# Issue order of the row-maximum matmuls in an attention kernel: second head first, and one single ahead of the second half's scores

## The chip, the cores and the metric

The kernel runs on one core of a Trainium2 chip. The metric is the device time of one execution in microseconds (us); lower is better. Five engines appear: TensorE (PE in the profile, PEld for its weight loads), VectorE (DVE), ScalarE (ACT), GpSimd (POOL) and the engine that issues the DMAs (SP).

## What is computed

For z of 4 x 1024 tokens of width 128 the reference computes, with xn the layer norm of z, an attention branch and a mixture of experts on the same xn, and joins them:

```python
s = attention(xn)            # 16 heads of width 8, softmax over 1024 keys, projection, plus its own input
g = silu(experts(xn))        # 8 experts, 128 -> 512 -> 128, the best 2 weighted by a softmax
return z + s * g
```

Inside the attention the part that matters is

```python
scores = einsum('bhqd,bhkd->bhqk', q, k) * scale
attn   = softmax(scores, axis=-1)        # needs each query's maximum over the 1024 keys
msa    = einsum('bhqk,bhkd->bhqd', attn, v)
```

## The kernel before

The program has two stages. The first (up to about 490 us) normalises, projects q, k and v, runs the experts and, beside them, finds the row maxima of the first nine and a half head pairs. The second is the attention loop, which the change touches.

**The loop.** Two heads make a head pair; there are 32 head pairs (`PAIRS`), and each has eight blocks of 128 keys (`KT`), so 256 blocks n = 8p + kt. In a block, for each half of the 1024 queries, TensorE computes the scores of both heads (`scores`, L993): two matmuls of 51 rows, head 0 in rows 0 to 50 of the array and head 1 in rows 64 to 114. Here the two halves are called scores A and scores B. ScalarE turns each half into exponentials (L844), 128 x 1024 at a time. Two blocks later TensorE multiplies the exponentials with the values (`pv`, L1014, four matmuls that the records show as eight). There are two score banks, so scores A or B wait until the exponential two halves back is done (`P >= s - 1`, L987).

**The maxima.** The negative row maxima must be subtracted inside the scores, so they are found ahead, for a later head pair, by extra matmuls (`max_scores`, L971) into other banks, and reductions on VectorE. Blocks 2 to 241 each hold three of them (`TRIO`): a duo (units 3k and 3k+1, banks 5 and 6) that VectorE reduces in one instruction (L1245, 128 x 1024), and a single (unit 3k+2, bank 7), reduced by L1249 (128 x 512). Unit numbers run over query tile, key half and head, with head 1 before head 0. Because a trio has three units, the duo is issued as head 1, head 0 in even blocks and as head 0, head 1 in odd ones; the single is head 1 in even blocks and head 0 in odd ones.

**Order of one block on TensorE:** scores A, duo, scores B, single, `pv` of the block before the last. VectorE's order: duo's reduction, now and then a small transposition (`max_turn`) or a reciprocal (`head_rden`, blocks with kt = 6), single's reduction; before the duo's reduction, now and then `half_min`. A duo waits until the previous duo is reduced, a single until the previous single is reduced (semaphore `R`, L966 to L969). ScalarE, after the second half of each block with kt = 1, copies out the finished head pair (`o_copy`, L835).

**SP's queue** during the loop: loads of the score operands (`sp_score_rows`), of the maxima's operands (`sp_max_rows`, which waits until the max matmuls of the head pair two earlier are done, semaphore `M`, L475), stores of head outputs and of denominators (`sp_heads`), and the way of the reciprocals (`sp_rden_out`, `sp_rden_in`).

Of the kernel before, what the change touches and what calls it, by code (L numbers as in the profile page):

```python
# [52 lines left out]
def attention_and_experts(nc, x, ln_w, ln_b, w_qkv, b_qkv, w_proj, b_proj, w1, b1, w2, b2, w_r, b_r, out):  # L53
    B, N, D = x.shape
    E, _, HID = w1.shape
    H = 16
    DH = D // H
# [4 lines left out]
    KT = N // P  # L62
# [29 lines left out]
    with ExitStack() as ctx:  # L92
# [3 lines left out]
        def sem(name):  # L96
            return ctx.enter_context(nc.semaphore(name))
# [81 lines left out]
        EARLY_PAIRS = 9  # L179
        EARLY = EARLY_PAIRS * 4 * NT + 2 * NT  # L180
        BLOCKS = PAIRS * KT
        MAX_FROM = 2
        TRIO = 3

        ALL_SINGLES = [m + (hh,) for m in MAXES for hh in (1, 0)]
        SINGLES = ALL_SINGLES[EARLY:]

        def block_units(n):

            first = TRIO * (n - MAX_FROM)  # L190
            if first < 0:
                return (), ()
            at = [min(len(SINGLES), first + k) for k in (0, 2, 3)]
            return range(at[0], at[1]), range(at[1], at[2])

        def done_block(p):

            return MAX_FROM + (4 * NT * (p + 1) - EARLY - 1) // TRIO

        min_at = {done_block(p) + 1: p for p in range(EARLY_PAIRS, PAIRS)}  # L200
        turn_at = {done_block(p) + 3: p for p in range(EARLY_PAIRS, PAIRS)}

        def mx_at(u):

            p, t, c, hh = SINGLES[u]
            return ((p % MXR) * 2 + c) * 2 * NT + hh * NT + t

        def max_bank(u):

            if u % TRIO == TRIO - 1:  # L210
                return bank[7]
            beside = u + 1 if u % TRIO == 0 else u - 1
            return bank[6 if beside < len(SINGLES) and mx_at(u) > mx_at(beside) else 5]
# [8 lines left out]
        def maxes_of(p):  # L222

            return (p + 1) * 4 * NT
# [23 lines left out]
        def S(name):  # L248

            if name not in sems:  # L250
                sems[name] = sem("s_" + name)
            return sems[name]
# [160 lines left out]
        def sp_rows(sp, p, q_to, k_to, name):  # L413

            b, slot = p // PB, p % 2
            for hh in range(2):
                h = 2 * (p % PB) + hh
                rows = slice(HALF * hh, HALF * hh + QROWS)
                for t, to in ((q_dram, q_to[rows, slot, :]),
                              (k_dram, k_to[rows, slot, hh, :] if k_to is k_m else k_to[rows, slot, :])):  # L420
                    rows_of = t[b].rearrange("(h d) s t -> h (d s) t", d=DH)[h]
                    sp.dma_start(to, rows_of).then_inc(S(f"{name}{slot}"), 16)
# [49 lines left out]
        def sp_max_rows(sp, p):  # L472

            if p > 1:
                sp.wait_ge(S("M"), maxes_of(p - 2))  # L475
            sp_rows(sp, p, q_m, k_m, "mst")

        def sp_score_rows(sp, p):
# [6 lines left out]
        def _(sp):  # L485
# [31 lines left out]
            for g in range(1, NG):  # L517
                if g + 1 < NG:
                    sp_load_x(sp, g + 1)
                sp_store_w(sp, g)  # L520
                sp_store_qk(sp, g)
                if g == 1:
                    sp.wait_ge(S("ones"), 1)
                    sp.wait_ge(S("max_zero"), 6)
                    sp.wait_ge(S("qp_st"), 2 * QP_ST)
                    for p in range(2):
                        sp_max_rows(sp, p)
                for p in {2: [2], 4: [5], 6: [8]}.get(g, []):
                    sp_max_rows(sp, p)
                spread_w(g)  # L530
                for p in {2: [3], 3: [4], 4: [6], 5: [7], 6: [9]}.get(g, []):
                    sp_max_rows(sp, p)
                for p in {2: [0], 3: [1], 4: [2, 3], 5: [4], 6: [5, 6], 7: [7]}.get(g, []):
                    sp_store_max(sp, p)
# [321 lines left out]
        def _(pe):  # L856
# [103 lines left out]
            def max_scores(u):  # L960

                p, t, c, hh = SINGLES[u]
                if (t, c, hh) == (0, 0, 1):
                    pe.wait_ge(S(f"mst{p % 2}"), 64 * (p // 2 + 1))
                if u == 0:
                    pe.wait_ge(S("R"), EARLY)  # L966
                    pe.wait_ge(S("vd"), NG)
                elif u >= TRIO and u % TRIO != 1:
                    pe.wait_ge(S("R"), EARLY + u - (1 if u % TRIO == 0 else 2))  # L969
                rows = slice(HALF * hh, HALF * hh + QROWS)  # L970
                pe.matmul(max_bank(u)[:, :], q_m[rows, p % 2, t * P:(t + 1) * P],  # L971
                          k_m[rows, p % 2, hh, c * TG:(c + 1) * TG], start=True, stop=True).then_inc(S("M"), 1)
# [8 lines left out]
            def scores(s, singles):  # L981

                n, a = divmod(s, 2)
                p, kt = divmod(n, KT)
                slot = p % 2
                if s > 1:
                    pe.wait_ge(S("P"), s - 1)  # L987
                if (kt, a) == (0, 0):
                    pe.wait_ge(S(f"st{slot}"), 64 * (p // 2 + 1))
                    pe.wait_ge(S(f"m_ld{slot}"), 32 * (p // 2 + 1))  # L990
                for hh in range(2):
                    rows = slice(HALF * hh, HALF * hh + SROWS)
                    i = pe.matmul(scores_bank[s % 2][:, hh * TG:(hh + 1) * TG], k_s[rows, slot, kt * P:(kt + 1) * P],  # L993
                                  q_s[rows, slot, a * TG:(a + 1) * TG], start=True, stop=True)
                i.then_inc(S("S"), 1)
                for u in singles:
                    max_scores(u)

            def pv(n):

                p, kt = divmod(n, KT)
                b = p // PB
                pe.wait_ge(S("P"), 2 * n + 2)
                if n == 0:
                    pe.wait_ge(S("v_ones"), 1)
                if kt == 0:
                    if p > 0:
                        pe.wait_ge(S("oe"), p)
                    else:
                        pe.wait_ge(S("o_zero"), 1)  # L1010
                for hh in range(2):
                    for a in range(2):
                        at = VC * (2 * hh + a)
                        i = pe.matmul(o_bank[at:at + VR, :], v_sb[:, b * KT + kt, 2 * (p % PB) + hh, :],  # L1014
                                      p_sb[:, n % PR, a, hh, :], start=(kt == 0), stop=(kt == KT - 1),
                                      skip_group_check=True)
                i.then_inc(S("PV"), 1)
# [49 lines left out]
            for n in range(BLOCKS):  # L1067
                p, kt = divmod(n, KT)
                halves = block_units(n)
                at = 2 * (n - ENDS_FROM)  # L1070
                scores(2 * n, halves[0])
                for step in ends.get(at, []):
                    step()
                if n == 0:
                    pe.wait_ge(S("stt"), NG * E)
                scores(2 * n + 1, halves[1])
                if n > 1:
                    pv(n - 2)
                for step in ends.get(at + 1, []):
                    step()  # L1080
# [320 lines left out]
```

## Time and profile before

| | value |
|---|---|
| median of 3 runs | 1038.07 us (1037.95 to 1039.21) |
| the profiled execution | 1036.06 us, span from first to last instruction 1034.3 us |
| TensorE's granted clock over the span | 0.998 |
| PE / DVE / ACT / POOL busy | 1004.9 / 842.5 / 860.0 / 350.7 us |
| exponentials, L844 | 512 of 1031 ns |
| duo reductions, L1245 | 240 of 1226 ns |
| single reductions, L1249 | 240 of 671 ns |
| score matmuls, L993 | 1024 of 385 ns |
| max matmuls, L971 | 720 of 378 ns |

Matmuls overlap in the records, so start-to-start times are what counts on TensorE. A row of the timeline gives the start, the time it takes, the engine, the line, what is written and read, how many instructions are merged in it, and in brackets the idle time before it with what ended it.

### The profile page before, as it was taken

To read this page: it belongs to the slowest core of one execution; us is meant where nothing else is said; L and a number is where in the kernel's file an instruction comes from. 1 tells how busy PE (TensorE), PEld (TensorE's weight loads), DVE (VectorE), ACT (ScalarE), POOL (GpSimd) and SP (SyncE) were. 2 spreads that over 40 slices of the span, in tenths; PEclk is the share of its full clock that TensorE was granted. 3 is DMA by queue.
4 is the path that set the end of the run, shared out by engine and by line. 5 is a ranking of instruction groups with operands and counts; after the bars stand their busy time and mean duration, and the time that the engine had idled before them with its cause. 6 is when DMAs were issued, how large, how long until landed. Compare 5 with 4: busy or idle time off the path is not lost.

```text
span 1034.3 us, 17005 instructions
## 1 busy us (share of the span) xinstructions
PE 1004.9 (97%) x5833; PEld 441.6 (43%) x5865; DVE 842.5 (81%) x1283; ACT 860.0 (83%) x1168; POOL 350.7 (34%) x432
## 2 busy tenths in 40 slices
PE   6999999999999999999999999999999999999997
PEld 4676666666666666667222222222222222222222
DVE  4767878778887887785798999989999999999943
ACT  7877667676767667667999999999999999999985
POOL 5795666656575665746100010001000001000010
PEclk9999999999999999999999999999999999999999
DMA  6432322415132241412421222122221222212103
GB/s 196 132 113 63 103 56 58 102 31 144 31 101 60 58 117 31 116 35 69 116 58 43 58 56 57 47 55 54 57 59 42 58 55 52 63 45 58 29 22 87
DMA packets 102955, 72.11 MB, mean 70 GB/s; under 512 B 25737, under 2 KB 87878, under 8 KB 102870
## 3 DMA queue, kind: packets, MB, share of 16 engines
q1 hardware_dynamic: 102870, 71.04, 26.4%
q8 instruction: 46, 0.75, 0.3%
q14 instruction: 39, 0.32, 0.1%
HBM read 53.12 MB, written 15.59 MB: 66 GB/s over the span
## 4 chain that ended last, share of the span: by engine, by line
PE 72%; ACT 18%; issue 3%; DVE 3%; POOL 0%; another core or an unknown queue 0%; ACTq 0%; DVEq 0%; POOLq 0%
ACT p_ring L844 17%; PE psum L1014 15%; PE psum L993 10%; PE psum L957 6%; PE psum L971 6%; PE psum L919 5%; PE psum L921 5%; PE psum L920 5%; PE psum L935 5%; PE psum L943 4%; PE psum L940 4%; PE psum L941 4%; DVE neg_max_half L1275 1%; PE psum L1042 1%; DVE ffn_t L1221 1%
## 5 line engine op out<-in xcount | busy, mean ns | idle before, releaser
L844 ACT ACTIVATE p_ring<-psum 128x1024 f32<-128x1024 f32 x512 | 494.3, 1031 | 22.9 <-PE psum L993 14.6
L1245 DVE TENSOR_REDUCE neg_max_half<-psum 128x2 f32<-128x1024 f32 x240 | 294.2, 1226 | 46.6 <-PE psum L971 36.3
L1014 PE MATMUL psum<-p_ring,v_sb 128*9 128x512 f32 x2048 | 267.6, 594 | 0.2 <-ACT o_sb L835 0.2
L1275 DVE TENSOR_REDUCE neg_max_half<-psum 128x1 f32<-128x512 f32 x304 | 199.9, 684 | 76.1 <-PE psum L957 61.4
L801 ACT ACTIVATE h_hi<-psum,cols 128x512 fp32r<-128x512 f32 x192 | 132.4, 690 | 115.1 <-PE psum L921 114.3
L659 POOL TENSOR_TENSOR h_lo<-h_split,h_hi 128x512 fp32r<-128x512 f32 x128 | 166.1, 1300 | 153.3 <-ACT h_split L804 153.0
L993 PE MATMUL psum<-q_stack,k_stack 51*128 51x512 bf16 x1024 | 198.4, 385 | 6.8 <-ACT p_ring L844 6.0
L971 PE MATMUL psum<-k_max_stack,q_max_stack 48*128 48x512 bf16 x720 | 182.3, 378 | 0.0
L993 PEld LDWEIGHTS psum<-q_stack,k_stack 51*128 51x128 bf16 x1024 | 49.1, 92 | 311.7 <-ACT p_ring L844 300.6
L1249 DVE TENSOR_REDUCE neg_max_half<-psum 128x1 f32<-128x512 f32 x240 | 161.1, 671 | 0.0
L613 POOL CAST neg_max_parts<-neg_max_rest 128x16 bf16<-128x16 f32 x32 | 6.5, 203 | 452.7 <-DVE neg_max_rest L1258 452.5
L919 PE MATMUL psum<-xn_t_hi,w_lo 128*128 128x512 f32 x256 | 144.3, 564 | 0.4 <-ACT h_split L804 0.4
L804 ACT ACTIVATE h_split<-psum,cols 128x512 f32<-128x512 f32 x192 | 131.6, 685 | 0.0
L920 PE MATMUL psum<-xn_t_hi,w_hi 128*128 128x512 f32 x256 | 101.4, 396 | 0.0
L921 PE MATMUL psum<-xn_t_lo,w_hi 128*128 128x512 f32 x256 | 101.4, 396 | 0.0
L957 PE MATMUL psum<-k_max_stack,q_max_stack 128*128 128x512 bf16 x272 | 93.3, 385 | 2.6 <-DVE neg_max_half L1275 1.6
L943 PE MATMUL psum<-h_lo,w_hi 128*128 128x512 f32 x192 | 76.1, 396 | 2.6 <-POOL h_lo L659 1.5
L940 PE MATMUL psum<-h_hi,w_lo 128*128 128x512 f32 x192 | 75.6, 394 | 0.0
L941 PE MATMUL psum<-h_hi,w_hi 128*128 128x512 f32 x192 | 74.8, 390 | 0.0
L650 POOL TENSOR_TENSOR acc<-acc,prod 128x512 f32<-128x512 f32 x48 | 64.4, 1342 | 11.7 <-DVE prod L1210 11.7
L1014 PEld LDWEIGHTS psum<-p_ring,v_sb 128*9 128x9 f32 x2048 | 31.3, 88 | 83.2 <-issue 81.1
L935 PE MATMUL psum<-h_full,w_full 128*128 128x512 f32 x128 | 65.3, 592 | 0.0
(117 smaller groups left out, 964.0 us busy)
## 6 DMA issues: line engine op xcount, KB each, us to landing
expert_w_bc<-expert_w_dram SPq DMA_DIRECT2D x64, 256.0 KB, 4.8
k_rows_dram<-qk_parts SPq DMA_DIRECT2D x24, 256.0 KB, 2.8
q_max_stack<-q_rows_dram SPq DMA_DIRECT2D x64, 96.0 KB, 2.5
k_max_stack<-k_rows_dram SPq DMA_DIRECT2D x64, 96.0 KB, 2.5
q_stack<-q_rows_dram SPq DMA_DIRECT2D x64, 96.0 KB, 2.5
k_stack<-k_rows_dram SPq DMA_DIRECT2D x64, 96.0 KB, 2.5
q_rows_dram<-qk_parts SPq DMA_DIRECT2D x8, 384.0 KB, 2.6
xz<-in_L_attn_z_dram SPq DMA_DIRECT2D x8, 256.0 KB, 4.8
```

The costliest lines, as they stand in the source:

```text
L659: pool.tensor_tensor(hl[:, (g * HS + j) % HR, :], h32[:, (g * HS + j) % FR, :], hh[:, (g * HS + j) % HR, :].bitcast(F32), ALU.subtract)\
L844: act.activation(p_sb[:, n % PR, a, :, :].rearrange("p h t -> p (h t)"), scores_bank[s % 2], ACT.Exp, scale=SCALE).then_inc(S("P"), 1)
L919: pe.matmul(o, w1l[:, e, ws], G(xh, g), start=True, stop=False)
L920: pe.matmul(o, w1h[:, e, ws], G(xh, g), start=False, stop=False)
L921: pe.matmul(o, w1h[:, e, ws], G(xl, g), start=False, stop=True).then_inc(S("h"), 1)
L957: pe.matmul(early_bank[m % 2][:, :], q_m[:, p % 2, t * P:(t + 1) * P], k_m[:, p % 2, hh, c * TG:(c + 1) * TG], start=True, stop=True).then ...
L971: pe.matmul(max_bank(u)[:, :], q_m[rows, p % 2, t * P:(t + 1) * P], k_m[rows, p % 2, hh, c * TG:(c + 1) * TG], start=True, stop=True).then ...
L993: i = pe.matmul(scores_bank[s % 2][:, hh * TG:(hh + 1) * TG], k_s[rows, slot, kt * P:(kt + 1) * P], q_s[rows, slot, a * TG:(a + 1) * TG], ...
L1014: i = pe.matmul(o_bank[at:at + VR, :], v_sb[:, b * KT + kt, 2 * (p % PB) + hh, :], p_sb[:, n % PR, a, hh, :], start=(kt == 0), stop=(kt == ...
L1245: dve.tensor_reduce(flat[:, at[0]:at[1] + 1:at[1] - at[0]], psum[:, 5 * TG:7 * TG].rearrange("p (u t) -> p u t", u=2), AX.X, ALU.max, nega ...
L1249: dve.tensor_reduce(flat[:, at[0]:at[0] + 1], max_bank(units[0]), AX.X, ALU.max, negate=True).then_inc(S("R"), 1)
L1275: dve.tensor_reduce(mx[:, p % MXR, c, hh * NT + t:hh * NT + t + 1], early_bank[m % 2], AX.X, ALU.max, negate=True).then_inc(S("R"), 1)
```

## The change

All trios are issued in one order: the head 1 unit of the duo, its head 0 unit, then the single (`issue_order`). The wait for `R` moves with it to whichever unit of the duo is issued first. Where a new head pair's first unit is now issued ahead of the last unit of the head pair before, the count at which `sp_max_rows` may load is raised by one (for head pairs from 11 on). And in the fourth block of each head pair (kt = 3, from block 11 on) the single is issued right behind the duo, ahead of scores B. Blocks with kt = 3 are odd blocks, so their duo was head 0, head 1 before and their single is head 0. Head pairs 1 to 29 have such a block with maxima in it, 29 in all.

```diff
+        KT_COPY = 3
+        def issue_order(units):
+            return sorted(units, key=lambda u: (u % TRIO == TRIO - 1, -SINGLES[u][3]))
@@ sp_max_rows
-                sp.wait_ge(S("M"), maxes_of(p - 2))
+                sp.wait_ge(S("M"), maxes_of(p - 2) + (1 if p - 2 >= EARLY_PAIRS else 0))
@@ max_scores
-                if u == 0:
+                leads = u % TRIO == TRIO - 1 or u == issue_order(range(u - u % TRIO, u - u % TRIO + 2))[0]
+                if u < TRIO and leads:
                     pe.wait_ge(S("R"), EARLY)
                     pe.wait_ge(S("vd"), NG)
-                elif u >= TRIO and u % TRIO != 1:
-                    pe.wait_ge(S("R"), EARLY + u - (1 if u % TRIO == 0 else 2))
+                elif u >= TRIO and leads:
+                    pe.wait_ge(S("R"), EARLY + u - u % TRIO - (0 if u % TRIO == TRIO - 1 else 1))
@@ scores
-                for u in singles:
+                for u in issue_order(singles):
                     max_scores(u)
@@ loop over blocks
-                scores(2 * n, halves[0])
+                ahead = n > KT and kt == KT_COPY
+                scores(2 * n, [*halves[0], *halves[1]] if ahead else halves[0])
...
-                scores(2 * n + 1, halves[1])
+                scores(2 * n + 1, () if ahead else halves[1])
```

## Rows read from the trace of the kernel before

**Rows 1.** The page, part 1: busy time, share, instructions of each engine.
```profile
PE 1004.9 (97%) x5833; PEld 441.6 (43%) x5865; DVE 842.5 (81%) x1283; ACT 860.0 (83%) x1168; POOL 350.7 (34%) x432
```
**Rows 2.** Busy time by stretches (stretch, length, engines in the order of Rows 1, clock).
```profile
700.00:720.00 20.00, 19.84 (x154) 4.40 (x150) 18.34 (x25) 19.36 (x22) 3.29 (x6) 1.00 0.20 49
```
**Rows 3.** Waits from 500 to 976 us: waiter, releaser, total us, times, longest.
```profile
PEld psum L971 <- DVE neg_max_half L1249: 7.0, 42, 0.4
PE psum L993 <- ACT p_ring L844: 4.4, 28, 0.2
```
**Rows 4.** Timeline, head pair 13: its fourth block (kt = 3) and the next.
```profile
709.32 3.79 ACT L844 ACTIVATE p_ring<-psum 128x1024 f32<-128x1024 f32 x4
...
710.58 0.39 PE L993 MATMUL psum<-q_stack,k_stack 51*128 51x512 bf16 x2
...
710.62 0.65 DVE L1249 TENSOR_REDUCE neg_max_half<-psum 128x1 f32<-128x512 f32 x1
...
710.80 0.38 PE L971 MATMUL psum<-k_max_stack,q_max_stack 48*128 48x512 bf16 x2
...
711.34 0.39 PE L993 MATMUL psum<-q_stack,k_stack 51*128 51x512 bf16 x2 [0.16 <-ACT p_ring L844]
711.35 0.10 PEld L971 LDWEIGHTS psum<-k_max_stack,q_max_stack 48*128 48x128 bf16 x1
711.57 0.38 PE L971 MATMUL psum<-k_max_stack,q_max_stack 48*128 48x512 bf16 x1
...
711.87 1.05 PE L1014 MATMUL psum<-p_ring,v_sb 128*9 128x512 f32 x8
...
712.85 0.39 PE L993 MATMUL psum<-q_stack,k_stack 51*128 51x512 bf16 x2
...
713.08 0.38 PE L971 MATMUL psum<-k_max_stack,q_max_stack 48*128 48x512 bf16 x2
...
713.30 0.38 PE L993 MATMUL psum<-q_stack,k_stack 51*128 51x512 bf16 x2
...
713.34 9.05 ACT L844 ACTIVATE p_ring<-psum 128x1024 f32<-128x1024 f32 x9 [0.23 <-PE psum L993]
```
**Rows 5.** Timeline, head pair 3, an odd block (kt = 5): duo, then scores B.
```profile
551.74 0.38 PE L971 MATMUL psum<-k_max_stack,q_max_stack 48*128 48x512 bf16 x2
...
551.96 0.38 PE L993 MATMUL psum<-q_stack,k_stack 51*128 51x512 bf16 x2
```
**Rows 6.** Timeline, head pair 14: single reduction of kt = 2, scores A of kt = 3.
```profile
726.80 0.68 DVE L1249 TENSOR_REDUCE neg_max_half<-psum 128x1 f32<-128x512 f32 x1
...
726.88 0.39 PE L993 MATMUL psum<-q_stack,k_stack 51*128 51x512 bf16 x2
```
**Rows 7.** Timeline, head pair 15: the same two instructions.
```profile
743.12 0.68 DVE L1249 TENSOR_REDUCE neg_max_half<-psum 128x1 f32<-128x512 f32 x1
...
743.23 0.39 PE L993 MATMUL psum<-q_stack,k_stack 51*128 51x512 bf16 x2
```
**Rows 8.** Timeline, head pair 20: the same two instructions.
```profile
824.98 0.68 DVE L1249 TENSOR_REDUCE neg_max_half<-psum 128x1 f32<-128x512 f32 x1
...
825.11 0.39 PE L993 MATMUL psum<-q_stack,k_stack 51*128 51x512 bf16 x2
```
**Rows 9.** Timeline, head pair 12, kt = 7: a single held by the reduction before it.
```profile
702.60 0.63 DVE L1249 TENSOR_REDUCE neg_max_half<-psum 128x1 f32<-128x512 f32 x1
...
703.28 0.09 PEld L971 LDWEIGHTS psum<-k_max_stack,q_max_stack 48*128 48x128 bf16 x1 [0.15 <-DVE neg_max_half L1249]
703.28 0.39 PE L971 MATMUL psum<-k_max_stack,q_max_stack 48*128 48x512 bf16 x1
...
703.60 1.04 PE L1014 MATMUL psum<-p_ring,v_sb 128*9 128x512 f32 x8
```
**Rows 10.** Timeline of SP, head pair 14: denominators out, their reciprocals out.
```profile
729.15 0.59 SPq L450 DMA_DIRECT2D den<-o_sb  x1
...
735.36 0.35 SPq L457 DMA_DIRECT2D rden_dram<-rden  x1
```

## The prediction

> **What bounds the kernel now.** The change acts only on the attention loop, from about 490 us to the end, so I read that stage alone. First the busy times: over the whole span TensorE is busy 97% of the time [rows 1], and in 20 us of the loop 19.84 us, against 19.36 for ScalarE and 18.34 for VectorE [rows 2]. No engine is loose there, and the clock is at its upper level, 2.4 GHz (granted 1.00), so a share tells little and the order of waits decides. Next the waits: in the loop TensorE's matmuls are recorded as held by ScalarE's exponentials 28 times, 4.4 us in all, 0.16 us each, and its weight loads for max matmuls by VectorE's single reduction 42 times, 7.0 us in all [rows 3]. 28 is nearly the number of head pairs that the change touches (29), so I looked for the place.
>
> It is the fourth block [rows 4]. Scores A start at 710.58, the duo at 710.80, and scores B only at 711.34, that is 0.54 us behind the duo, where in the next block they start 0.22 us behind it (713.08 to 713.30). What they wait for: four exponentials run from 709.32 to 713.11 without a gap, (3.79 - 1.03) / 3 = 0.92 us apart with the mean duration of 1.03, because ScalarE lost time to the copy of the head pair before; the second of them ends near 709.32 + 0.92 + 1.03 = 711.27. So TensorE loses 0.54 - 0.22 = 0.32 us here, once per head pair. After that come the single (711.57, 0.23 behind), `pv` (711.87, 0.30 behind) and the next block's scores A (712.85, 0.98 behind).
>
> **Part 1: the duo's order.** Half of the 240 duos, 120, change from head 0, head 1 to head 1, head 0. Both orders stand in the trace. In an odd block that nothing holds, scores B follow 0.22 us behind the duo [rows 5]; in an even one, 0.22 us as well [rows 4]. The reduction waits for both units either way. Price 0, bounds one hundredth of a microsecond per block either way, 1.2 us if all 120 moved by it; I take 0, since both orders read the same to that digit.
>
> **Part 2: the raised count for `sp_max_rows`.** It can hold SP by at most one more block (712.85 - 710.58 = 2.27 us [rows 4]). Queued behind it are the second step of the reciprocals' way, the stores of the heads and of the denominators; VectorE waits for the latter. The denominators go out at 729.15 and their reciprocals, already computed, at 735.36 [rows 10]: 6.2 us, against 2.27. The reciprocal is computed at a fixed place, kt = 6, so a later landing is covered; without that cover it would cost VectorE the excess alone. Loads for the maxima come later too, but they serve a head pair whose units start a head pair's worth of blocks later. Price 0.
>
> **Part 3: the single ahead of scores B, 29 times.** What it removes: the single's 0.23 us between scores B and `pv`. What it adds: scores B now stand behind the single, and the single needs the previous single reduced. So there are three candidates for the start of the single and of scores B, and the latest counts.
> - TensorE itself: duo at 0.22 after scores A, single at 0.44, scores B at 0.66.
> - ScalarE: scores B not before 711.34 - 710.58 = 0.76.
> - VectorE: the single's reduction of the block before ends at some time R, and the held single starts about 0.05 later: a reduction ended at 702.60 + 0.63 = 703.23, the single started at 703.28 [rows 9]. I take 0.06 for the rounding.
>
> The third is the latest in nearly all blocks. Then scores B start 0.22 behind the single and `pv` 0.31 behind scores B (0.30 after a single [rows 4]). A held start costs a little more: after a held single `pv` came 0.32 later, not 0.30 or 0.31 [rows 9]; I charge 0.01 per block. So the new `pv` stands at R + 0.06 + 0.22 + 0.31 + 0.01 = R + 0.60, and the old one 711.87 - 710.58 = 1.29 to 1.30 behind scores A; I use 1.30.
>
> R depends on what else VectorE had to do in the block before. A head pair's maxima take 32 units and eight blocks issue 24, so the positions of the extra steps repeat every four head pairs, and one head pair of each class stands for it:
> - 13 (1, 5, ... 29: eight): a transposition falls in kt = 2, R = 710.62 + 0.65 - 710.58 = 0.69. New 1.29, gain 0.01; call it 0, as this is the rounding [rows 4].
> - 14 (seven): R = 726.80 + 0.68 - 726.88 = 0.60. New 1.20, gain 0.10; with rounding 0.09 to 0.10 [rows 6].
> - 15 (seven): R = 743.12 + 0.68 - 743.23 = 0.57. New 1.17, gain 0.13 [rows 7].
> - 20 (seven): R = 824.98 + 0.68 - 825.11 = 0.55. New 1.15, gain 0.15 [rows 8].
>
> Sum: 8 x 0 + 7 x (0.09 + 0.13 + 0.15) = 2.6 us. Classes vary (single head pairs lie 0.15 off), so the sum is good to perhaps 0.6 us.
>
> Is it kept? Scores A of the next block come earlier by the gain, and its scores B then meet the fourth exponential, which ends at 713.11; with 0.06 for the signal they may start at 713.17, and started at 713.30 [rows 4]. So 0.13 of the gain is free and at most 0.02 of the last class is held; if nothing made that up the sum would be 2.45. The fourth exponential itself does not move: its scores would land at R + 0.28 + 0.49 (the 713.34 - 712.85 from scores A to their exponential) = 1.46 at the latest, and ScalarE begins it now at 713.11 - 1.03 - 710.58 = 1.50. ScalarE then idles 0.23 us before the next block's first exponential [rows 4], more than any gain, so the later blocks follow TensorE and the lead stays.
>
> What the moved single does to VectorE: its reduction stands behind the duo's in order anyway, so an earlier single brings nothing there.
>
> **The total.** The profiled execution took 1036.06 us with a span of 1034.3; the change would bring 1033.5 and 1031.7. The median of the runs lies 2.0 us above that execution; I take the same 2.6 us off it: 1038.07 - 2.6 = 1035.5 us, 0.25% faster. About 0.2% (2.1 us) is what a measurement of this kernel can tell from no change, so the forecast lies just beyond.
>
> **Rivals.**
> - **The single's weight load is laid bare (no change).** Held by VectorE, the single cannot load its weights early. If the load (0.09 us [rows 9]) came on top each time, 29 x 0.09 = 2.6 us would be lost: 1038.1. Against it: in rows 9 the load and the held matmul both stand at 703.28, and `pv` came only 0.01 late. For it: there the next instruction was `pv`, here it is a score matmul whose own load follows.
> - **Loads wait for the row group too (slower).** The order becomes head 1, head 0, head 0, head 0, head 1: three matmuls in a row on the same rows of the array. If a load could not run under a matmul on the same rows, the single's and then scores B's loads, 0.09 and 0.10 us, would be laid bare: 29 x 0.19 = 5.5 us, net 2.9 us slower, 1041.0; it decides from 0.09 us per block on. Against it: in rows 4 the single (head 0) loads at 711.35, while the head 0 matmul of scores B, started at 711.34, is in flight, and starts 0.23 after it. For it: three in a row on the same rows are nowhere in the trace. The Trainium skill's page "TensorE: Matmul & The Clock Gate", section "Part 3: Packing small matmuls — row/col tiling", states this rule: a weight load overlaps matmuls in flight only where their row group differs. By that rule the time is the 1041.0 of this rival; the load at 711.35 speaks against it.
> - **VectorE does not hold the single (much faster).** Then scores B start at ScalarE's 0.76 and `pv` 0.31 behind, 1.07 for 1.30: 29 x 0.23 = 6.7 us, 1031.4. It needs R below about 0.48; the four classes show 0.55 to 0.69.
> - **The change brings nothing because the lead is given back.** If ScalarE's chain of exponentials were the true end, TensorE's lead would turn into the next wait for it: 1038.1. Against it: the 0.23 us idle of ScalarE at 713.34 [rows 4].
>
> **How the numbers follow.** Forecast 0.68 (own range 1034.7 to 1036.3; of it 0.55 beyond 0.2%), VectorE not holding 0.05, load laid bare 0.10, lead given back 0.09, loads and row group 0.08. Faster by over 0.2%: 0.55 + 0.05 = 0.60. Within: 0.13 + 0.10 + 0.09 = 0.32. Slower: 0.08. The range takes in the forecast and the two cases near no change, with half a microsecond for the runs' spread: 1034.3 to 1038.5; the cases left out hold 0.13.
>
> **What would show it.** In the fourth blocks the single should start 0.05 to 0.06 us after the previous single's reduction ends, with the wait on VectorE now recorded there some 28 times; scores B 0.22 behind it with the 28 waits on ScalarE of 0.16 us gone from the list; `pv` 1.15 to 1.30 behind scores A in four classes; the blocks after unchanged in their spacing. The forecast is wrong if scores B come 0.3 us or more behind the single, if odd and even blocks differ in the 0.22 from duo to scores B, or if the wait at kt = 4 grows by what kt = 3 gains.

## The result, and the profile after

The changed kernel takes 1035.18 us, median of 9 runs (1033.65 to 1036.98), against 1038.09 us before (9 runs, 1037.43 to 1039.39): a ratio of 0.997, 95% interval 0.9961 to 0.998, 2.9 us less. The forecast was 1035.5. A ratio with its interval is estimated from all the fast runs and is not the quotient of two medians; one slow execution of 1955 us, in the experiment with short reductions on the kernel before, is left out of its ratio.

The page of the changed kernel, its busy times and the chain that ended last by engine, then that chain in the kernel before:

```profile
PE 1005.4 (97%) x5833; PEld 442.2 (43%) x5865; DVE 842.8 (82%) x1283; ACT 860.4 (83%) x1168; POOL 351.2 (34%) x432
...
PE 85%; DVE 6%; issue 3%; ACT 2%; POOL 0%; another core or an unknown queue 0%; DVEq 0%; ACTq 0%; POOLq 0%
```

```profile
PE 72%; ACT 18%; issue 3%; DVE 3%; POOL 0%; another core or an unknown queue 0%; ACTq 0%; DVEq 0%; POOLq 0%
```

The busy times are those of [rows 1]; no work went away. The chain did change: ScalarE, 18% of it before, has 2%, and VectorE, 3% before, has 6%. (Lines moved with the edit: scores L999, max matmuls L977, `pv` L1020, duo reduction L1252, single reduction L1256, exponentials L849.)

The list of waits of the changed kernel, 500 to 976 us, the two that answer to [rows 3]:

```profile
PEld psum L977 <- DVE neg_max_half L1256: 21.7, 71, 0.6
...
PE psum L999 <- ACT p_ring L849: 0.2, 1, 0.2
```

The 28 waits of 0.16 us on ScalarE are down to one, and the waits on VectorE's single reduction went from 42 to 71, 29 more, as many as there are moved singles. In 28 of the 29 fourth blocks the single starts 0.06 us behind the end of that reduction; in head pair 16 the reduction ends early, and the single follows the duo at TensorE's own pace, 0.45 us behind scores A. The timeline of the changed kernel, head pair 13, fourth block, which answers to [rows 4] (the max matmuls of a block are now merged in one row; the single's start is that of its weight load):

```profile
709.99 0.39 PE L999 MATMUL psum<-q_stack,k_stack 51*128 51x512 bf16 x2
...
710.04 0.65 DVE L1256 TENSOR_REDUCE neg_max_half<-psum 128x1 f32<-128x512 f32 x1
710.22 0.92 PE L977 MATMUL psum<-k_max_stack,q_max_stack 48*128 48x512 bf16 x3
...
710.75 0.09 PEld L977 LDWEIGHTS psum<-k_max_stack,q_max_stack 48*128 48x128 bf16 x1 [0.63 <-DVE neg_max_half L1256]
710.76 0.10 PEld L999 LDWEIGHTS psum<-q_stack,k_stack 51*128 51x128 bf16 x2
710.76 0.59 PE L999 MATMUL psum<-q_stack,k_stack 51*128 51x512 bf16 x2
...
711.28 1.04 PE L1020 MATMUL psum<-p_ring,v_sb 128*9 128x512 f32 x8
```

The previous single's reduction ends at 710.04 + 0.65 = 710.69, the single starts at 710.75, `pv` 0.53 later at 711.28, so 1.29 behind scores A as before: this head pair gains only 0.01. The others, in the same view: head pair 17, of the same class, then 14, 15 and 20 with the block behind it.

```profile
775.15 0.65 DVE L1256 TENSOR_REDUCE neg_max_half<-psum 128x1 f32<-128x512 f32 x1
...
775.17 0.39 PE L999 MATMUL psum<-q_stack,k_stack 51*128 51x512 bf16 x2
...
776.40 1.04 PE L1020 MATMUL psum<-p_ring,v_sb 128*9 128x512 f32 x8
```

```profile
726.28 0.39 PE L999 MATMUL psum<-q_stack,k_stack 51*128 51x512 bf16 x2
...
727.47 1.05 PE L1020 MATMUL psum<-p_ring,v_sb 128*9 128x512 f32 x8
```

```profile
742.53 0.39 PE L999 MATMUL psum<-q_stack,k_stack 51*128 51x512 bf16 x2
...
743.69 1.05 PE L1020 MATMUL psum<-p_ring,v_sb 128*9 128x512 f32 x8
```

```profile
823.69 0.68 DVE L1256 TENSOR_REDUCE neg_max_half<-psum 128x1 f32<-128x512 f32 x1
...
823.85 0.39 PE L999 MATMUL psum<-q_stack,k_stack 51*128 51x512 bf16 x2
...
824.96 1.05 PE L1020 MATMUL psum<-p_ring,v_sb 128*9 128x512 f32 x8
...
826.17 0.38 PE L977 MATMUL psum<-k_max_stack,q_max_stack 48*128 48x512 bf16 x2
...
826.44 0.39 PE L999 MATMUL psum<-q_stack,k_stack 51*128 51x512 bf16 x2
```

`pv` now stands 1.23, 1.19, 1.16 and 1.11 us behind scores A, where it stood at 1.30. In the last one the next block pays some back: scores B there start 826.44 - 826.17 = 0.27 us behind the duo and not 0.22. Over all 29 fourth blocks `pv` came 3.3 us earlier in sum.

**Where the time is counted.** One stretch of the loop holds all 29 touched blocks and nothing else that differs: from scores A of block 8 to scores A of block 255. The first and the last row of it, kernel before, then after:

```profile
508.47 0.39 PE L993 MATMUL psum<-q_stack,k_stack 51*128 51x512 bf16 x2
...
1018.12 0.39 PE L993 MATMUL psum<-q_stack,k_stack 51*128 51x512 bf16 x2
```

```profile
508.93 0.39 PE L999 MATMUL psum<-q_stack,k_stack 51*128 51x512 bf16 x2
...
1015.81 0.39 PE L999 MATMUL psum<-q_stack,k_stack 51*128 51x512 bf16 x2
```

509.65 us and 506.88 us: 2.77 us less. The rest of the 3.3 us, some 0.5, was given back, mostly in the blocks right behind. The spans differ by only 2.3 (1034.3 and 1032.0), as in this execution the stage ahead, which the change does not touch, took 0.46 us longer. The experiments are read by this stretch too, since the times of the runs spread by up to 4 us, in part for a reason that lies ahead of the touched blocks (see the last section).

### The profile page after: what moved, and what is told of

Same layout as the page of the kernel before. It is cut to its first block, busy times and chain, and to the rows that moved or that the text cites. A ratio compares the mean times of both kernels' runs of the same rounds, so it can differ in the third digit from the quotient of the medians.

```text
span 1032.0 us, 17014 instructions
## 1 busy us (share of the span) xinstructions
PE 1005.4 (97%) x5833; PEld 442.2 (43%) x5865; DVE 842.8 (82%) x1283; ACT 860.4 (83%) x1168; POOL 351.2 (34%) x432
## 4 chain that ended last, share of the span: by engine, by line
PE 85%; DVE 6%; issue 3%; ACT 2%; POOL 0%; another core or an unknown queue 0%; DVEq 0%; ACTq 0%; POOLq 0%
PE psum L1020 22%; PE psum L999 13%; PE psum L977 10%; PE psum L962 6%; PE psum L924 5%; PE psum L926 5%; PE psum L925 5%; PE psum L940 5%; PE psum L948 4%; PE psum L945 4%; PE psum L946 4%; DVE neg_max_half L1256 1%; DVE neg_max_half L1252 1%; DVE neg_max_half L1282 1%; ACT p_ring L849 1%
## 5 line engine op out<-in xcount | busy, mean ns | idle before, releaser
L849 ACT ACTIVATE p_ring<-psum 128x1024 f32<-128x1024 f32 x512 | 494.2, 1030 | 20.1 <-PE psum L999 9.7
L1252 DVE TENSOR_REDUCE neg_max_half<-psum 128x2 f32<-128x1024 f32 x240 | 294.3, 1226 | 43.8 <-PE psum L977 34.8
L1020 PE MATMUL psum<-p_ring,v_sb 128*9 128x512 f32 x2048 | 267.5, 594 | 0.2 <-ACT o_sb L840 0.2
L999 PE MATMUL psum<-q_stack,k_stack 51*128 51x512 bf16 x1024 | 201.5, 385 | 2.3 <-ACT p_ring L849 1.7
L977 PE MATMUL psum<-k_max_stack,q_max_stack 48*128 48x512 bf16 x720 | 182.2, 378 | 1.5
L999 PEld LDWEIGHTS psum<-q_stack,k_stack 51*128 51x128 bf16 x1024 | 49.0, 92 | 297.8 <-ACT p_ring L849 285.8
L1256 DVE TENSOR_REDUCE neg_max_half<-psum 128x1 f32<-128x512 f32 x240 | 161.2, 672 | 0.0
L1020 PEld LDWEIGHTS psum<-p_ring,v_sb 128*9 128x9 f32 x2048 | 31.3, 88 | 79.4 <-issue 77.3
```

What stands on the lines that cost most here:

```text
L849: act.activation(p_sb[:, n % PR, a, :, :].rearrange("p h t -> p (h t)"), scores_bank[s % 2], ACT.Exp, scale=SCALE).then_inc(S("P"), 1)
L1252: dve.tensor_reduce(flat[:, at[0]:at[1] + 1:at[1] - at[0]], psum[:, 5 * TG:7 * TG].rearrange("p (u t) -> p u t", u=2), AX.X, ALU.max, nega ...
L1256: dve.tensor_reduce(flat[:, at[0]:at[0] + 1], max_bank(units[0]), AX.X, ALU.max, negate=True).then_inc(S("R"), 1)
```

## The experiments

Theory: the gain comes from part 3 alone, where the moved single fills TensorE's wait for ScalarE; VectorE's previous single reduction sets how far it can move. Rivals: the duo's order carries the gain; a single ahead of scores B is good anywhere; VectorE is not what limits it.

**The order alone.** The new order and the raised count stay, the single does not move.

```diff
-                ahead = n > KT and kt == KT_COPY
+                ahead = False
```

> The new issue order (head 1, head 0 in every duo) and the raised count for the maxima's loads, with every single left behind scores B. Theory (the order of the duo costs nothing, scores B follow 0.22 us behind it either way): the same as before within 1.2 us, the waits on ScalarE of 0.16 us in the fourth blocks still there some 28 times. Rival (the order carries the gain or part of it): 1 to 3 us faster than before.

1037.37 us against 1038.16, ratio 0.9996 (0.9985 to 1.0008); the stretch takes 509.58 us, 0.07 less than before. Its list of waits has the old entries back:

```profile
PEld psum L977 <- DVE neg_max_half L1256: 7.2, 43, 0.4
PE psum L999 <- ACT p_ring L849: 4.4, 28, 0.2
```

So parts 1 and 2 together move the loop by less than 0.1 us.

**The move alone.** The single moves; the duo keeps the old order, and the count for `sp_max_rows` is not raised.

```diff
-            return sorted(units, key=lambda u: (u % TRIO == TRIO - 1, -SINGLES[u][3]))
+            return sorted(units, key=lambda u: u % TRIO == TRIO - 1)
@@
-                sp.wait_ge(S("M"), maxes_of(p - 2) + (1 if p - 2 >= EARLY_PAIRS else 0))
+                sp.wait_ge(S("M"), maxes_of(p - 2))
```

> The single ahead of scores B in the fourth blocks, with the duo left in its old order (there head 0, head 1, then the single of head 0). Theory: the whole gain, 2.6 to 2.9 us faster than before, as with the full change. Rival (three matmuls of head 0 in a row matter, for good or ill): with head 1 between them the time differs from the full change by 29 x 0.09 = 2.6 us or more, either way.

1035.05 us against 1038.16, ratio 0.9969 (0.9959 to 0.9979); the stretch takes 506.90 us, 2.75 less than before and within 0.02 of the full change. With head 1's or head 0's unit ahead of the single, the time is the same: the row group of the neighbour does not matter here.

**The move in another block.** The full change with the sixth block of each head pair in place of the fourth.

```diff
-        KT_COPY = 3
+        KT_COPY = 5
```

> The same change with the single moved in each head pair's sixth block (kt = 5) in place of the fourth. Theory (the move pays only where scores B wait for ScalarE anyhow; elsewhere VectorE holds the single and scores B with it): in the sixth block the single starts about 0.67 us and pv about 1.21 us behind scores A where pv stood at 1.07, so 0.14 us lost in 22 head pairs and about 0.2 in the seven where a transposition falls in the block before: 4 to 5 us slower than before. Rival (moving a single ahead of scores B is good anywhere, as it lies better among matmuls of its row group): as fast as the change or at least no slower than before.

1042.31 us against 1038.16, ratio 1.0044 (1.003 to 1.0058), 4.2 us slower; the stretch takes 514.11 us, 4.5 more than before. The timeline, head pair 20, sixth block:

```profile
834.01 0.39 PE L999 MATMUL psum<-q_stack,k_stack 51*128 51x512 bf16 x2
...
834.68 0.09 PEld L977 LDWEIGHTS psum<-k_max_stack,q_max_stack 48*128 48x128 bf16 x1 [0.50 <-DVE neg_max_half L1256]
...
835.22 1.04 PE L1020 MATMUL psum<-p_ring,v_sb 128*9 128x512 f32 x8
```

The same block in the kernel before:

```profile
829.34 0.39 PE L993 MATMUL psum<-q_stack,k_stack 51*128 51x512 bf16 x2
...
829.87 0.39 PE L993 MATMUL psum<-q_stack,k_stack 51*128 51x512 bf16 x2
...
830.41 1.05 PE L1014 MATMUL psum<-p_ring,v_sb 128*9 128x512 f32 x8
```

The single starts at 0.67 and `pv` at 1.21 behind scores A, both as expected, where `pv` stood at 1.07. Scores B stood at 0.53 there, ahead of the 0.67 at which VectorE lets the single start; in the fourth block they stood at 0.76, and VectorE lets the single start at 0.76 or earlier. The same edit is worth 2.8 us in one block and costs 4.5 in another: what decides is whether scores B wait there for ScalarE longer than the single is held by VectorE.

**VectorE's part, taken away.** In blocks with kt = 2 the single's reduction reads 256 of its 512 scores, so those maxima are taken over half of the unit's keys. Once with the full change, once with the kernel before.

```diff
-                row_max(halves[1])
+                row_max(halves[1], TG // 2 if n > KT and kt == 2 else TG)
@@
-                    dve.tensor_reduce(flat[:, at[0]:at[0] + 1], max_bank(units[0]), AX.X, ALU.max,
+                    dve.tensor_reduce(flat[:, at[0]:at[0] + 1], max_bank(units[0])[:, 0:cols_of], AX.X, ALU.max,
```

> The full change, and in the blocks with kt = 2 the single's reduction reads only half of its 512 scores (so those maxima are taken over half of the keys). It should end about 0.27 us earlier. Theory (VectorE sets the moved single's start; once it is out of the way the next limit is ScalarE, at 0.76 us for scores B of the fourth block and at scores B of the fifth): the single at 0.45 to 0.5 us, pv at 1.09 us behind scores A in every class, and only some 0.14 us per head pair kept, since scores B of kt = 4 are then held for about 0.06 to 0.09 us: 4 to 4.5 us faster than before, 1 to 1.5 us faster than the change. Rival A (nothing holds after VectorE): 29 x 0.23 = 6.7 us faster than before. Rival B (VectorE's reduction is not what holds the single): as the change, about 3 us.

> The kernel before, with the same shortened reduction in the blocks with kt = 2. Theory: there the single of the fourth block starts 0.29 us or more after that reduction ends and does not wait for it, so nothing moves: the same as before within 0.5 us. Rival (any time given back to VectorE is a gain): 1 us or more faster than before, and the step from before to the change with short reductions then says less of the hold.

With the change: 1034.85 us against 1038.07, ratio 0.9966 (0.9955 to 0.9978); the stretch takes 505.47 us, 4.2 less than before and 1.4 less than the change. On the kernel before: 1036.31 against 1038.07, ratio 0.9991 (0.9981 to 1.0001), and a stretch of 509.69, 0.04 more. By the runs alone the first can't be told from the change (1034.85 and 1035.18, and 3.2 us below before where 4 to 4.5 were expected), and the second shows 1.8 us where 0 was expected, with 1 inside its interval; by the stretch both came as expected. The timeline with the change, head pair 20, from the short reduction on:

```profile
822.20 0.41 DVE L1256 TENSOR_REDUCE neg_max_half<-psum 128x1 f32<-128x256 f32 x1
...
822.40 0.39 PE L999 MATMUL psum<-q_stack,k_stack 51*128 51x512 bf16 x2
...
823.17 0.39 PE L999 MATMUL psum<-q_stack,k_stack 51*128 51x512 bf16 x2
823.49 1.05 PE L1020 MATMUL psum<-p_ring,v_sb 128*9 128x512 f32 x8
...
824.69 0.38 PE L977 MATMUL psum<-k_max_stack,q_max_stack 48*128 48x512 bf16 x2
...
825.00 0.39 PE L999 MATMUL psum<-q_stack,k_stack 51*128 51x512 bf16 x2
```

Scores B start at ScalarE's 0.77 again, `pv` at 1.09: 0.21 us ahead of the 1.30 of before. But in the next block scores B stand 0.31 behind the duo and not 0.22: ScalarE takes back 0.09. With VectorE out of the way the gain per head pair ends near 0.14 us (16.30 us from this fourth block to the next before, 16.16 now), which is why 4.2 us came and not 6.7.

**VectorE's extras behind the single's reduction.** Nothing is left out here; the transposition and the reciprocal change places with the single's reduction. Once with the full change, once with the kernel before.

```diff
-                if n in turn_at:
-                    max_turn(turn_at[n])
-                if p > 0 and kt == (6 if p < PAIRS - 1 else 5):
-                    head_rden(p - 1)
                 for step in ends.get(at, []):
                     step()
                 row_max(halves[1])
+                if n in turn_at:
+                    max_turn(turn_at[n])
+                if p > 0 and kt == (6 if p < PAIRS - 1 else 5):
+                    head_rden(p - 1)
```

> The full change, and VectorE does the transposition and the reciprocal behind the single's reduction of their block and no longer ahead of it. Theory (the single's start is set by the end of the previous single's reduction): the eight head pairs with a transposition in kt = 2 gain up to 0.08 us each, and the held singles after a reciprocal or a transposition elsewhere some 0.02 to 0.03 us each, 30 and 15 times: 1 to 1.5 us faster than the change, about 4 us faster than before. Rival (VectorE only passes the work on to its next duo): no faster than the change, within 0.5 us.

> The kernel before, and VectorE does the transposition and the reciprocal behind the single's reduction. Theory: the gain of the moved extras with the change (1.4 us) comes in part from the fourth blocks with a transposition ahead of them (8 x 0.08 = 0.7 us), which do not wait for VectorE in the kernel before, so here only the held singles of the other blocks are left: 0.5 to 1.2 us faster than before. Rival (the two are independent): 1.4 us or more faster than before.

With the change: 1033.78 us against 1038.16, ratio 0.9956 (0.9941 to 0.997), the fastest of all; the stretch takes 505.18 us, 4.5 less than before and 1.7 less than the change. On the kernel before: 1036.87 against 1038.07, ratio 0.999 (0.9981 to 0.9999); the stretch takes 508.46 us, 1.2 less. The two edits are not independent: the extras are worth 1.7 us with the change, where 1 to 1.5 were expected, and 1.2 without it. From head pair 20's fourth block to the next it now takes 16.16 us, as with the short reductions, and the single there starts at 0.53 behind scores A, ahead of ScalarE's 0.77 for scores B: in most head pairs ScalarE is again the limit. The timeline with the change, head pair 13, where so far the transposition stood ahead of the reduction:

```profile
708.77 0.68 DVE L1256 TENSOR_REDUCE neg_max_half<-psum 128x1 f32<-128x512 f32 x1
708.88 0.39 PE L999 MATMUL psum<-q_stack,k_stack 51*128 51x512 bf16 x2
...
709.37 0.23 DVE L1272 STREAM_TRANSPOSE neg_max_t<-neg_max_parts 128x64 bf16<-128x64 bf16 x1
709.50 0.09 PEld L977 LDWEIGHTS psum<-k_max_stack,q_max_stack 48*128 48x128 bf16 x1 [0.50 <-DVE neg_max_half L1256]
...
710.04 1.05 PE L1020 MATMUL psum<-p_ring,v_sb 128*9 128x512 f32 x8
```

The single starts 0.62 and `pv` 1.16 us behind scores A, where the change alone gave 0.76 and 1.29.

## Why the prediction was right or wrong

- **What bounds the loop.** Right: the change filled the wait for ScalarE in the fourth block, and of its 28 entries one is left in the list of waits.
- **Part 1, the order, at 0.** Right: 0.07 us over 247 blocks, with the order alone. The bound of 1.2 us was not needed.
- **Part 2, SP's later loads, at 0.** Right, by the same experiment, which holds the raised count too.
- **Part 3, the sum.** 2.6 us forecast, 2.77 measured in the stretch. That it came so near is in part luck: the classes of 13, 14, 15 and 20 shortened by 0.45, 0.77, 0.72 and 0.83 us in all, from one fourth block to the next, where 0, 0.63, 0.91 and 1.05 were put, and the misses nearly cancel. The formula held: in head pair 13 the single starts 0.06 behind the reduction's end and `pv` 0.53 behind the single, where 0.06 and 0.54 were put. Classes 14 and 15 gave 1.19 and 1.16 where 1.20 and 1.17 were forecast.
- **The first class was mis-sized.** Its gain was put at 0, with R = 0.69 taken from the trace of before. Head pair 13 does gain next to nothing, but head pair 17 has R = 775.15 + 0.65 - 775.17 = 0.63 and `pv` at 1.23. R is counted from scores A, and these come later against VectorE when the block ahead of them waits for ScalarE: in head pair 17 scores B of that block stand 0.29 us behind its duo (773.33 to 773.62, the exponential that they wait for ends at 773.56), 0.07 more than in head pair 13 (708.22 to 708.44). Head pair 13 follows head pair 12, which gained nothing and so brought no lead with it. So R is not fixed per class. The head pairs of this class shortened by 0.055 to 0.09 us, except 13, by 0.01.
- **The last class was mis-sized the other way.** Head pair 20's `pv` came 0.19 earlier, not 0.15 (R = 823.69 + 0.68 - 823.85 = 0.52), and the step "at most 0.02 of the last class is held" failed: scores B of the next block waited 0.05 us, and 0.14 us per head pair was kept. The 0.13 that the prediction called free held; the gain was larger than the 0.15 put against it. Head pair 20 does not stand for its whole class: in 12 R was 0.62 and nothing was gained, in 4 and 16 it was 0.48 and 0.24.
- **Scores B 0.22 behind the single.** Missed as a start, without a price: the first of the two starts when ScalarE lets it, in head pair 13 at 710.76, 0.01 behind the single. Only the second waits for the single, and `pv` waits for both.
- **Rivals.** A weight load laid bare (1038.1) and loads that wait for the row group (1041.0) are out: `pv` would stand 0.09 or 0.19 later than the 0.54 put behind the single, and it stands at 0.53. In head pair 13 the loads of scores B start at 710.76 with the single's matmul, started 0.01 earlier on head 0's rows, in flight. The rule of the Trainium skill's page "TensorE: Matmul & The Clock Gate", section "Part 3: Packing small matmuls — row/col tiling", that loads overlap only with matmuls of another row group, does not hold in these rows. The lead given back to ScalarE is real but small: 0.01 us in the next block in the class of 15, about 0.06 in four of the last class and 0.09 in head pairs 4 and 16, as with the short reductions. VectorE not holding the single is out as the rule by the 28 singles that start 0.06 behind the reduction; in head pairs 4 and 16 it came true in effect, as scores B start there at ScalarE's 0.77 and `pv` at 1.09.

## What to carry to other kernels

An instruction can be moved into another engine's wait at no cost only as far as its own wait allows; read both ends from the timeline, block by block, and the difference is the gain. The same move in a block where the outer wait is the shorter one cost more (4.5 us) than it brings in the right one (2.8), so choose the place by the wait, not by the pattern. When a move makes a new releaser the last one (here VectorE's single reduction), look at what stands ahead of it in its queue: putting two small steps behind it took 1.7 us off the loop. Only 0.5 of that comes with the move, as the same edit brings 1.2 us without it.

## What the runs showed of the hardware

**Matmuls on two row groups can change places.** In 27 of the 29 fourth blocks of the changed kernel the records show head 1's matmul of scores B, which is issued second and carries the signal `S`, starting before head 0's, by 0.04 to 0.22 us (in the other two, 4 and 16, ScalarE held both until the single was 0.23 and 0.32 us under way). In the kernel before it happens in none of the 512 pairs. Head 0's matmul, on the single's rows, follows the single by 0.22 us; head 1's, on rows that are free, starts when ScalarE lets it. It shows as the row of two matmuls that takes 0.59 us in head pair 13 in place of 0.39. The signal then belongs to the matmul that ends first by the modelled ends, up to 0.2 us ahead of the other. Here ScalarE was still busy and began 0.10 us or more after both; no wait guarantees that. Whoever puts one signal on the last of such a set should not lean on the order of issue.

**Executions differ in the loop's first blocks, ahead of the change.** In the nine profiled executions the time from the first scores A to those of block 8 was 15.7 us in six and 17.3 to 18.2 in three. The busy times by stretches (stretch, length, engines in the order of the page, clock, DMA share, GB/s), the kernel with the order alone, then the kernel before:

```profile
494.00:497.00 3.00, 1.74 (x10) 0.40 (x8) 0.48 (x1) 3.00 (x5) 1.27 (x1) 0.79 0.16 46
497.00:500.00 3.00, 3.00 (x15) 0.36 (x15) 1.82 (x2) 1.94 (x3) 0.00 (x0) 0.50 0.96 282
```

```profile
494.00:497.00 3.00, 1.44 (x10) 0.39 (x8) 0.47 (x2) 3.00 (x5) 1.26 (x1) 1.00 0.25 67
497.00:500.00 3.00, 2.99 (x26) 0.65 (x26) 2.42 (x3) 2.83 (x4) 0.00 (x0) 1.00 1.01 286
```

In the loop's first blocks TensorE idles for some 0.5 us ahead of several score matmuls, here in the kernel with the order alone and then in the kernel before:

```profile
495.32 0.39 PE L999 MATMUL psum<-q_stack,k_stack 51*128 51x512 bf16 x2 [0.52 <-ACT p_ring L849]
496.24 0.61 PE L999 MATMUL psum<-q_stack,k_stack 51*128 51x512 bf16 x2 [0.53 <-ACT p_ring L849]
```

```profile
495.17 0.39 PE L993 MATMUL psum<-q_stack,k_stack 51*128 51x512 bf16 x2 [0.53 <-ACT p_ring L844]
496.09 0.39 PE L993 MATMUL psum<-q_stack,k_stack 51*128 51x512 bf16 x2 [0.53 <-ACT p_ring L844]
```

In the first the granted clock then falls to 0.50, its lower level of 1.2 GHz; in the other it stays at 2.4 GHz through the same waits. It costs 1.6 to 2.5 us when it happens, nearly as much as the whole change brings. What tips it was not tried.
